# Feed-forward stage: order of the opening, six weight tiles a chunk, low-part verdict at chunk five

**Profiler page.** The page is one execution under the profiler, slowest core; times in us unless marked ns, Lnnn a source line. Parts: engine busy times, 40 slices in busy tenths (PEclk is TensorE's granted clock), DMA queues, the critical chain, the costliest instruction groups (busy, mean ns, idle before and its releaser), DMA issues.

```text
span 1343.7 us, 21116 instructions
## 1 busy us (share of the span) xinstructions
PE 1299.8 (97%) x6982; PEld 1105.5 (82%) x6982; DVE 988.6 (74%) x2475; ACT 771.1 (57%) x1668; POOL 562.8 (42%) x601
## 2 busy tenths in 40 slices
PE   5999999996999999999999999999999999999997
PEld 4777888876888888888888888888888888888886
DVE  6945453126978786878787988897887878787995
ACT  5734443224756566566566656665576657566653
POOL 1222232226535453544445535543544546354431
PEclk9999999997999999999999999999999999999999
DMA  7658775420531272137113833452134126212313
GB/s 230 185 189 306 267 272 197 119 62 8 141 104 40 64 199 61 25 84 200 41 32 100 229 95 96 138 151 64 48 122 130 48 64 171 90 24 72 126 68 106
DMA packets 117455, 160.15 MB, mean 119 GB/s; under 512 B 18529, under 2 KB 68193, under 8 KB 116833
## 3 DMA queue, kind: packets, MB, share of 16 engines
q1 hardware_dynamic: 117344, 158.77, 39.4%
HBM read 120.86 MB, written 37.88 MB: 118 GB/s over the span
## 4 chain that ended last, share of the span: by engine, by line
PE 86%; DVE 6%; issue 3%; DMA 2%; ACT 2%; POOL 1%; SPq 0%; POOLq 0%; DVEq 0%; ACTq 0%
PE s_ps L1191 14%; PE a_ps L1215 13%; PE s_ps L1173 13%; PE y_ps L1228 12%; PE gu L520 11%; PE t_ps L1204 8%; PE s_ps L1174 6%; PE y L535 5%; PE s_ps L1181 2%; DVE pT L1117 1%; DVE pbuf L1110 1%; DMA wqkvT_scratch<-stage 1%; DMA raw<-in_wd 1%; DMA raw<-in_wg 1%; DVE heads L1078 1%
## 5 line engine op out<-in xcount | busy, mean ns | idle before, releaser
L1030 ACT CAST pT<-t_ps 128x512 fp32r<-128x512 f32 x288 | 164.1, 588 | 134.2 <-PE t_ps L1204 115.8
L1173 PE MATMUL s_ps<-wT,xt 128*128 128x512 f32 x672 | 239.0, 397 | 0.0
L1117 DVE TENSOR_TENSOR pT<-t_ps,pT 128x512 fp32r<-128x512 f32 x288 | 195.2, 684 | 40.0 <-ACT pT L1030 38.6
L1110 DVE CUSTOM_DVE_ANT_0 pbuf<-s_ps,hide 128x128 f32<-128x128 f32 (+7 forms) x256 | 191.5, 749 | 44.6 <-PE s_ps L1191 42.7
L1191 PE MATMUL s_ps<-k_low,q 128*128 128x512 f32 (+3 forms) x768 | 197.1, 371 | 10.8 <-DVE k_low L1097 7.2
L1018 ACT ACTIVATE pbuf<-pbuf,least 128x128 f32<-128x128 f32 (+7 forms) x256 | 199.4, 784 | 5.4 <-DVE least L1110 5.3
L1228 PE MATMUL y_ps<-woT,aT 128*128 128x512 f32 x768 | 186.9, 392 | 1.3 <-POOL aT L978 1.3
L1174 PE MATMUL s_ps<-wT,xt 128*128 128x256 f32 x672 | 188.0, 280 | 0.0
L1215 PE MATMUL a_ps<-pT,v_low 128*128 128x512 f32 x624 | 175.7, 402 | 1.3 <-DVE pT L1117 1.3
L1228 PEld LDWEIGHTS y_ps<-woT,aT 128*128 128x128 f32 x768 | 141.9, 188 | 30.9 <-POOL aT L978 1.7
L1191 PEld LDWEIGHTS s_ps<-k_low,q 128*128 128x128 f32 x768 | 131.5, 193 | 32.6 <-issue 4.6
(11 more groups left out here) (116 smaller groups left out, 2190.4 us busy)
## 6 DMA issues: line engine op xcount, KB each, us to landing
xt<-xT_scratch SPq DMA_DIRECT2D x56, 512.0 KB, 4.0
wT<-wqkvT_scratch SPq DMA_DIRECT2D x48, 512.0 KB, 7.3
lb<-l_scratch SPq DMA_DIRECT2D x64, 256.0 KB, 4.4
woT<-woT_scratch SPq DMA_DIRECT2D x32, 512.0 KB, 6.0
wqkvT_scratch<-stage SPq DMA_DIRECT2D x24, 512.0 KB, 3.5
xT_scratch<-xT SPq DMA_DIRECT2D x4, 2048.0 KB, 7.1
woT_scratch<-stage SPq DMA_DIRECT2D x16, 512.0 KB, 2.9
raw<-in_wqkv SPq DMA_DIRECT2D x24, 256.0 KB, 4.1
```

The lines of the kernel that those rows point to most:

```text
L1030: act.copy(pT[:, k % PT_RING, 0, :], t_ps[:, k % 2, :]).then_inc(pthi_done, 1)
L1110: dve.tensor_tensor_reduce(weights(it, u, h), s_ps[:, slot, 0:cols(u)], hide[:, NST * P - cols(u):], 1.0, HIDDEN, ALU.add, ALU.min, accum_ ...
L1117: dve.tensor_tensor(pT[:, k % PT_RING, 1, :], t_ps[:, k % 2, :], pT[:, k % PT_RING, 0, :], ALU.subtract).then_inc(ptlo_done, 1)
L1173: pe.matmul(s_ps[:, slot, 0:REP * D], lhs, wT[:, wp, c, 0:REP * D], start=first, stop=final)
```

**Old kernel.**

- median of 3 runs: 1348.45 us (1346.88 to 1348.96)
- the profiled execution's own time: 1345.47 us
- its span: 1343.7 us
- TensorE busy: 1299.8 us (97%)
- VectorE busy: 988.6 us (74%)
- ScalarE busy: 771.1 us (57%)
- GpSimd busy: 562.8 us (42%)

**Task.**

```python
x = L0_attn_x                      # (2, 1024, 512) f32
xn = layernorm(x)
s = attention(xn, w_qkv, w_o, ...) # 16 heads, 4 key/value heads, D = 128, causal
gate = silu(qlinear(xn, wq_gate, s_gate))   # W = (wq - 128) * scale, HID = 1408
up = qlinear(xn, wq_up, s_up)
g = silu(qlinear(gate * up, wq_down, s_down))
return x + s * g
```

**Patch.** The verdict is formed in slot 4 instead of 5; six weight tiles are split in a slot instead of five; the second tile of group 1 is turned in slot 5 instead of 4. In the opening, VectorE norms x before it splits any weight; ScalarE makes the high part of x after two weights instead of four; the first silu and the first gating come ahead of weights 6 and 7. The first gate product waits at first only for the high part of x and takes its passes in the order high*high, low weight*high x, high weight*low x, waiting for the low x ahead of the last of these.

```diff
--- before.py
+++ after.py
@@ -47,11 +47,11 @@
 
 
 SLOTS = TG * NC
-JUDGED = 6
+JUDGED = 5
 WEIGHTS = [("g", 0), ("u", 0)] + [w for c in range(1, NC) for w in (("g", c), ("u", c), ("d", c - 1))] + [("d", NC - 1)]
 STAGED = QKV_TILES + H
 OPENING = 8
-TURN_CHUNKS = ((2, 4, 7, 9), (2, 4, 6, 8), (2, 4, 6, 8), ())
+TURN_CHUNKS = ((2, 5, 7, 9), (2, 4, 6, 8), (2, 4, 6, 8), ())
 
 FfnStage = namedtuple("FfnStage", "pool sp act dve pe xT gate_done up_done yscaled stage_out g_out staged_on")
 
@@ -60,7 +60,7 @@
 
     if s < 0:
         return list(range(OPENING))
-    return [i for i in range(OPENING + 5 * s, OPENING + 5 * s + 5) if i < len(WEIGHTS)]
+    return [i for i in range(OPENING + 6 * s, OPENING + 6 * s + 6) if i < len(WEIGHTS)]
 
 
 def staged_in(s):
@@ -356,10 +356,15 @@
                 for j in staged:
                     high_of_staged(j)
 
-            highs(weights_in(-1)[:4], [])
+            highs(weights_in(-1)[:2], [])
             for k in range(TPG):
                 high_of_x(k)
-                highs(weights_in(-1)[4 + k:5 + k], [])
+                if k == 1:
+                    highs(weights_in(-1)[2:3], [])
+            highs(weights_in(-1)[3:6], [])
+            silu(0)
+            highs(weights_in(-1)[6:], [])
+            high_of_h(0)
             for s in range(SLOTS):
                 g, c = divmod(s, NC)
                 weights, staged = weights_in(s), staged_in(s)
@@ -367,11 +372,13 @@
                     if i % 2:
                         squares_of_odd_low(i)
                 highs(weights[:2], staged[:1])
-                silu(s)
+                if s > 0:
+                    silu(s)
                 if c == 1 and g > 0:
                     gates(g - 1)
                 highs(weights[2:4], staged[1:])
-                high_of_h(s)
+                if s > 0:
+                    high_of_h(s)
                 for k in tiles_turned(s):
                     high_of_x(k)
                 highs(weights[4:], [])
@@ -460,12 +467,17 @@
                 if k:
                     moments_of(k - 1)
             moments_of(TPG - 1)
-            lows(weights_in(-1)[:2], [])
             for k in range(TPG):
                 norm_of(k)
+            for i in weights_in(-1)[:2]:
+                low_of_weight(i)
             for k in range(TPG):
                 low_of_x(k)
-                lows(weights_in(-1)[2 + k:3 + k], [])
+            for i in weights_in(-1)[2:6]:
+                low_of_weight(i)
+            for i in weights_in(-1)[0:6:2]:
+                even_low_bits(i)
+            gated(0)
             lows(weights_in(-1)[6:], [])
             for s in range(SLOTS):
                 g, c = divmod(s, NC)
@@ -479,7 +491,8 @@
                     moments_of(k)
                 if s == JUDGED - 1:
                     judge()
-                gated(s)
+                if s > 0:
+                    gated(s)
                 if s == JUDGED - 1:
                     dve.wait_ge(counted, 1)
                     dve.tensor_copy(wide[:, :], prep[:, 0:1]).then_inc(wide_done, 1)
@@ -511,14 +524,20 @@
                     pe.wait_ge(h_done if its_side else silu_done, earlier + 1)
                 if g == 0:
                     pe.wait_ge(lo_done, weight_count("gu"[side], c))
-                if c == side == 0:
+                if n == side == 0:
+                    pe.wait_ge(xhi_done, TPG)
+                elif c == side == 0:
                     pe.wait_ge(xlo_done, (g + 1) * TPG)
                 out = gu[:, use % GU_RING, :].rearrange("p (t n) -> p t n", t=TPG)
                 passes = ((0, 0), (0, 1), (1, 0)) if low_weights else ((0, 0), (0, 1))
-                for k in range(KC):
-                    for at, (wp, xp) in enumerate(passes):
-                        last = pe.matmul(out, w[:, c, wp, k, :], xT[:, g % 2, :, xp, k, :],
-                                         start=k == at == 0, stop=k == KC - 1 and at == len(passes) - 1)
+                products = [(k, wp, xp) for k in range(KC) for wp, xp in passes]
+                if n == side == 0:
+                    products = [(k, wp, xp) for wp, xp in ((0, 0), (1, 0), (0, 1)) for k in range(KC)]
+                for at, (k, wp, xp) in enumerate(products):
+                    if n == side == 0 and (k, xp) == (0, 1):
+                        pe.wait_ge(xlo_done, TPG)
+                    last = pe.matmul(out, w[:, c, wp, k, :], xT[:, g % 2, :, xp, k, :],
+                                     start=at == 0, stop=at == len(products) - 1)
                 last.then_inc(up_done if side else gate_done, 1)
 
             def down(n, low_weights):
@@ -543,7 +562,7 @@
                     turn(k)
                 if n == JUDGED - 1:
                     pe.wait_ge(any_low_done, 1)
-                    pe.wait_ge(xlo_done, TPG + 2)
+                    pe.wait_ge(xlo_done, TPG + 1)
                     pe.matmul(prep[:, 0:1], ones[:, :], any_low[:, :], start=True, stop=True).then_inc(counted, 1)
                 if n > 0:
                     down(n - 1, low_weights)
```

**Forecast.** TensorE was taken to bound the kernel (86% of the chain of waits). A 7.9 us ceiling (1340.5 us) was expected mostly not to arrive: 0 to +3 us, VectorE's waits perhaps filling better; predicted 1348.6 us, range 1344 to 1352.

**Effect.** About level: a run takes 0.43% more time than it did.

The changed kernel takes 1353.22 us, median of 13 runs (1349.69 to 1355.42), against 1346.88 us for the kernel before, also 13 runs (1345.32 to 1348.96). The ratio is 1.0043, 95% interval 1.0034 to 1.0051: 5.8 us slower by the ratio. The profiled execution took 1353.22 us and spans 1351.4 us, against 1345.47 and 1343.7.

What follows compares the result with a forecast made beforehand.

Steps and rivals of the forecast that it cites:

- The start near 14.2, 5 us sooner: Opening: with norms ahead of the weights, the first gate product starts near 14.2 instead of 19.36, 5 us sooner.
- One chunk sooner is 2.8 us: Verdict: a chunk costs 8.35 us of TensorE before it and 5.57 after, so one chunk sooner is 2.8 us.
- ScalarE reaches weight 8 near 26, and the store again lies on the loads behind it: Opening: weight 8 near 26 against 23.0, and the 2 MB store of x again ahead of loads.
- h of chunk 1 comes near 38 and its down product near 41, as before; the verdict comes near 62: After the opening: chunk 1's h and down product at their former times, the verdict near 62 instead of 65.7.
- The sum: First 72 us: chunk 5 ends at 72 to 75 against 71.87, so 0 to +3 us.
- A start after 4 us idle also cost 1.4 us in clock: TensorE's first gate products: 12 took 4.36 us after the idle time, later 2.96.
- The sixth tile a slot: VectorE's splits: 0.6 us for its low part and half of a 0.6 us bit test, 8.3 us a chunk or more.

Runs made afterwards that it cites:

- changed, squares behind two tiles: The changed kernel with ScalarE's squares of the odd low parts behind the first two high parts of a slot instead of ahead of them; ratio 1.0035 to the kernel before.

**Why the prediction was wrong.**

The forecast was 1348.6 us, no change beyond 0.2%, range 1344 to 1352; it started from 1348.45 us, the median of three executions. The kernel takes 1353.22 us against 1346.88, the median of 13, and is 5.8 us slower by the ratio of 1.0043.

The main cause: in the changed kernel the weight tiles, not TensorE, set the pace of most of the first 70 us. The first activation and gating now stand ahead of weight tiles 6 and 7. So ScalarE waits for the first gate product and VectorE for the first up product (3.60 and 3.21 us idle) before they go on splitting, and tile 8 is taken at 27.1 us instead of 23.0. The loads and the 2 MB store of x move back with it (the store from 24.83 to 29.53). The load of tile 14 is issued 2.5 us later and then lies behind the store for 8.44 us; the tile is taken at 38.95 instead of 33.94. TensorE, which starts 4.8 us sooner, stands for 9.5 us where before it stood for 0.3, and then runs for a while at a granted clock of 0.62 and 0.50.

Three numbers show it. With the store moved five slots later the changed kernel is 2.0 us slower than the kernel before instead of 5.8. The same move in the kernel before gives nothing (ratio 1.0001), so the store costs only where the loads are on the path. With the first gating put back behind tiles 6 and 7 the loss is 2.6 us. The two gains, 3.8 and 3.2 us, are together more than the 5.8 of the loss: they are two ways to shorten one chain, and were not tried together.

About half of the lateness of tile 8 is not the order itself. The new order makes the splits wait for the first gate product, and in the profiled execution that product ran slow, 5.05 us to the start of the next. With the new opening alone it took 2.86 us, ScalarE waited 1.41 us instead of 3.60 (2.2 us less), and tile 8 was taken at 24.20. So the order ties tile 8 to the speed of TensorE's first product, on which it did not depend before; how often that product is slow over all executions is not known.

The account, from the first gate product to the gate product of chunk 6: 52.5 us before, 64.7 after. The earlier verdict should have made it 49.7 (chunk 5 at 5.57 instead of 8.35), so 15 us were lost: 9.1 us more of standing; 4.5 us of half clock behind the two long stands (4.45 instead of 2.73 us for the first down product, 6.02 instead of 3.23 for the turn and the second down product); 0.9 us in the first gate product; 0.5 us not placed. Against that stand 4.8 us of earlier start, and 2.8 for the verdict, which leaves 15.0 - 4.8 - 2.8 = 7.4 us in the profiled runs.

Point by point:

- "The start near 14.2, 5 us sooner": right, 14.58, 4.8 us sooner. "One chunk sooner is 2.8 us": right as a price.
- "ScalarE reaches weight 8 near 26, and the store again lies on the loads behind it": right as a mechanism, 27.1.
- "h of chunk 1 comes near 38 and its down product near 41, as before; the verdict comes near 62": this is the step that failed. The sum took tile 8 as 3 us later and yet left the down product of chunk 1 where it had been. The lateness did not vanish behind the store, it grew: 4.1 us at tile 8, 5.0 at tile 14. What VectorE does after that is in sequence with it: the gating of chunk 1 came at 41.55 (before at 36.03), its down product, which comes after the turn of token tile 4, at 48.27 (before at 41.20), and the verdict at 68.2 instead of 62.
- Not in the sum at all: the stand of 4.66 us before the first down product. GpSimd takes the scale of token tile 4 ahead of the low part of the first h, and that scale's moments sat on VectorE behind weight tiles 8 and 9 until 29.9 us, while h had been ready since 24.1. With that order turned round alone the stand went, another of 8.24 us came, and the ratio was 1.0048 against 1.0043: visible, but not the cause of the time.
- "A start after 4 us idle also cost 1.4 us in clock": the price is right, but no later stand was forecast, so none was added. Two more such starts came, 1.7 and 2.8 us.
- The sixth tile a slot: expected to cost VectorE its spare time. With the six tiles and the earlier verdict alone the kernel was 1.5 us slower than before (1.0011, 1.0001 to 1.0021), with the opening alone 3.1 us (1.0023, 1.0013 to 1.0033). So the opening looks the larger part, though the two intervals meet.

That the time goes by the end of the weight path, and not by the stands themselves, is seen in the kernels that form the verdict in slot 4 (the count product's start in one profiled execution each, and the ratio to the kernel before from all executions):

| kernel | count at, us | ratio |
|---|---|---|
| six tiles and earlier verdict alone | 62.07 | 1.0011 |
| changed, store five slots later | 62.10 | 1.0015 |
| changed, first gating put back | 63.47 | 1.0019 |
| changed, squares behind two tiles | 65.56 | 1.0035 |
| changed, low h first on GpSimd | 67.20 | 1.0048 |
| changed | 68.27 | 1.0043 |

Before, the count stood at 66.74 with chunk 5 already done. In slot 4 it leaves chunk 5 (5.57 us) and a turn (0.44) to do, so it had to come before 66.74 - 6.01 = 60.7 us to gain anything. None of these kernels did. By that sum a count at 62.07 should lose 1.3 us and was measured at 1.5, one at 63.47 should lose 2.7 and was measured at 2.6. The last two rows are out of order, but their intervals overlap. Not tried: the new opening with a weight path that keeps up, so whether the earlier start can be had at all stays open.

**What to carry to other kernels.**

An earlier start of the busiest engine can be worth nothing if a second path (load, split, free the ring's place, load) already arrives just in time: follow that path to its last member before counting the gain, and see what the reordering does to its first one. Work put ahead of such a path on in-order engines costs it the whole wait, not its own duration. A long stand in a timeline is not yet the cost: removing one of 4.66 us brought one of 8.24 us; the landing times of the path told more than the stands did.

**What the runs showed of the hardware.**

- A large store ahead of a small load in the same queue holds the load for nearly its own length: the 2 MB store took 7.8 us in the kernel before and 8.3 in the changed one, and 256 KB loads behind it 7.92 and 8.44 us; in the same part of the chain they took 2.65 and 3.80 us with the store moved away.
- The clock after a stand: behind stands of 4.66, 3.51 and 8.24 us 12 products took 4.6, 5.4 and 4.9 us instead of 2.9. (The 5.4 us are with a turn just ahead.) Behind one of 1.78 us they kept their speed, behind one of 2.33 us they took 4.59. Behind the branch, 8 products took 3.32 us after a stand of 1.92 (squares moved) and 2.10 after one of 2.09 (kernel before with the store moved), where 2.03 is usual. So the length of the stand alone did not order the cost.
- The first gate product took 5.21 us in the changed kernel and 3.03 us with the opening alone, with the same work just ahead of it (the turns) and the same stand of 0.77 us. Of the six kernels with the new opening it was fast in three profiled executions (2.86 to 2.88 us to the next product) and slow in three (4.50 to 5.05). The granted clock stands at 1.00 in both stretches:

```profile
14.58:19.63 5.05, 5.05 (x12) 3.96 (x13) 4.70 (x8) 1.69 (x3) 0.00 (x0) 1.00 0.56 170
```

```profile
13.88:16.74 2.86, 2.86 (x12) 2.33 (x13) 2.86 (x5) 1.70 (x3) 0.00 (x0) 1.00 0.26 90
```

  By its durations the first ran at about half clock. So the column does not show the clock at the start of these executions. The Trainium skill, page "TensorE: Matmul & The Clock Gate", section "Seeing it yourself", warns that the trace's clock events have been unreliable on this chip; these two rows are such a case. A first product of changing speed, with the weight path waiting for it, may also be why the changed kernel's times spread more (1349.69 to 1355.42) than those of the kernel before (1345.32 to 1348.96); no run here separates that.
